# A hybrid attention and FFN kernel: TensorE takes the score tiles and the transposes of two units at a time

**Trace summary.** How to read it: one execution, slowest core, us unless ns; L and a number is a source line. 1 busy time by engine, 2 the same in 40 slices (tenths; PEclk the granted TensorE clock), 3 DMA queues, 4 the chain that set the end, 5 groups by cost and what they waited for, 6 DMA issues and landing times.

```text
span 1266.6 us, 21241 instructions
## 1 busy us (share of the span) xinstructions
PE 1118.8 (88%) x6552; PEld 783.9 (62%) x6552; DVE 889.5 (70%) x1662; ACT 842.5 (67%) x1989; POOL 441.2 (35%) x280
## 2 busy tenths in 40 slices
PE   2126899898999989899999999999999999999997
PEld 1124567566656756666676666766676676667674
DVE  6997988979788888975665566665655665565542
ACT  1104777676767777686776768677777777677774
POOL 7662847657473756711111111111111111111100
PEclk7556999999999999999999999999999999999999
DMA  3003323232333223223332333233332322333330
GB/s 116 0 0 84 84 61 81 68 83 50 74 83 83 66 58 83 66 65 78 84 72 58 77 83 77 56 83 91 76 70 70 83 72 60 91 84 92 84 92 9
DMA packets 56942, 90.07 MB, mean 71 GB/s; under 512 B 8648, under 2 KB 14800, under 8 KB 56912
## 3 DMA queue, kind: packets, MB, share of 16 engines
q1 hardware_dynamic: 56912, 89.70, 30.2%
HBM read 3.68 MB, written 2.10 MB: 5 GB/s over the span
## 4 chain that ended last, share of the span: by engine, by line
PE 67%; DVE 19%; ACT 6%; issue 6%; DVEq 0%; DMA 0%; POOL 0%; SPq 0%; ACTq 0%; POOLq 0%
PE heads_out L1279 17%; PE turned L1261 13%; PE scores L1253 8%; PE scores L1254 7%; DVE s_o L953 4%; PE misc L1207 4%; PE misc L1209 3%; PE misc L1208 3%; PE side L1315 3%; DVE neg_max L865 3%; ACT probs L659 3%; DVE a_s L918 2%; DVE f_xn L812 2%; PE side L1292 2%; PE misc L1231 1%
## 5 line engine op out<-in xcount | busy, mean ns | idle before, releaser
L865 DVE TENSOR_REDUCE neg_max<-scores 128x1 f32<-128x512 f32 x512 | 347.4, 681 | 268.4 <-PE scores L1254 267.5
L659 ACT ACTIVATE probs<-scores,neg_max 128x512 f32<-128x512 f32 x512 | 355.8, 695 | 101.3 <-DVE neg_max L865 99.5
L665 ACT ACTIVATE probs_t<-turned 128x512 f32<-128x512 f32 x512 | 308.1, 602 | 146.2 <-PE turned L1261 145.0
L1261 PE MATMUL turned<-ident,probs 128*128 128x128 f32 x2048 | 309.7, 274 | 16.1 <-ACT probs L659 15.7
L1261 PEld LDWEIGHTS turned<-ident,probs 128*128 128x128 f32 x2048 | 248.1, 141 | 80.5 <-ACT probs L659 31.6
L1253 PE MATMUL scores<-k_lo,q_rows 128*128 128x512 f32 x512 | 256.5, 501 | 5.8 <-DMA k_twice<-k_hi 5.8
L1279 PE MATMUL heads_out<-probs_t,v_sb 128*64 128x512 f32 x1024 | 236.7, 605 | 0.7 <-ACT probs_t L665 0.7
L531 POOL TENSOR_TENSOR scale_w<-gate,recip 128x512 f32<-128x512 f32 x64 | 67.1, 1048 | 423.6 <-DVE recip L870 423.6
L1254 PE MATMUL scores<-k_twice,q_rows 128*128 128x512 f32 x512 | 203.5, 398 | 0.0
L1279 PEld LDWEIGHTS heads_out<-probs_t,v_sb 128*64 128x64 f32 x1024 | 68.4, 138 | 128.8 <-issue 127.9
L404 POOL TENSOR_TENSOR a_prod<-a_p,s_qkv 128x2048 f32<-128x2048 f32 x27 | 124.7, 4617 | 57.5 <-ACT a_p L685 27.2
(11 more groups left out here) (149 smaller groups left out, 1507.5 us busy)
## 6 DMA issues: line engine op xcount, KB each, us to landing
q_rows<-q_hi SPq DMA_DIRECT2D x128, 256.0 KB, 3.8
k_twice<-k_hi SPq DMA_DIRECT2D x256, 128.0 KB, 2.9
q_rows<-q_lo SPq DMA_DIRECT2D x128, 128.0 KB, 3.7
out_dram<-x_all SPq DMA_DIRECT2D x8, 256.0 KB, 2.4
probs_t<-in_L_ffn_Wkv_dram SPq DMA_DIRECT2D x1, 512.0 KB
x_all<-in_L_attn_a_x_dram SPq DMA_DIRECT2D x1, 256.0 KB, 2.7
probs_t<-in_L_ffn_Wq_dram SPq DMA_DIRECT2D x1, 256.0 KB
wo<-in_L_ffn_Wo_dram SPq DMA_DIRECT2D x1, 256.0 KB
```

The costliest lines, as they stand in the source:

```text
L659: nc.scalar.activation(probs[:, u % 4, :], scores[u % 3][:, :], ACT.Exp, bias=neg_max[:, u:u + 1], accum_out=row_sum[:, u:u + 1]).then_inc ...
L665: nc.scalar.activation(probs_t[:, h % 4, :, t * P:(t + 1) * P], turned[u % 2][:, :].rearrange("p (c q) -> p c q", c=NT), ACT.Copy)\
L865: nc.vector.tensor_reduce(neg_max[:, u:u + 1], scores[u % 3][:, :], AX.X, ALU.max, negate=True)\
L1261: last = nc.tensor.transpose(tile_of(turned[u % 2], c), probs[:, u % 4, c * P:(c + 1) * P], ident[:, :])
```

**Timings so far.**

| what | before |
|---|---|
| median of 3 runs | 1266.92 us (1265.01 to 1267.16) |
| profiled execution: its own time, its span | 1268.3 us, 1266.6 us |
| mean granted TensorE clock | 0.960 |
| TensorE matmul busy | 1118.8 us, 88% |
| VectorE busy | 889.5 us, 70% |
| ScalarE busy | 842.5 us, 67% |
| GpSimd busy | 441.2 us, 35% |
| 700 to 840 us: TensorE, ScalarE, VectorE busy | 134.75, 100.71, 83.38 us of 140 |
| q_lo, k_lo subtraction on VectorE (L843) | 690 ns |
| s_qkv copy on ScalarE (L675) at 778.54 us | 0.54 us |

**Task.**

```python
x = x + attn_a(layernorm(x))      # 16 heads of 8, softmax over the heads of one position
x = x + ffn(layernorm(x))
x = x + attn_b(layernorm(x))      # linear attention over buckets of 64 positions
x = x + ffn(layernorm(x))

def ffn(x):                       # 8 heads of 64, 512 x 512 scores per head
    s = sigmoid(x @ Ws); gate = s where among the top 3 of 8, else 0
    q, k, v = heads(x @ Wq), heads(x @ Wkv)
    attn = softmax(q * 64**-0.5 @ k.T)
    proj = einsum('bhtd,hde->bhte', attn @ v, Wo) + bo
    return einsum('bhte,bth->bte', proj, gate)
```

**Change tried.**

```diff
             def scores_step(n, u):
                 h, t = u // NT, u % NT
                 p, a = h // 2, h % 2
+                if u % 2 and u > 1:
+                    pe.wait_ge(exp_done, n * UNITS + (u - 2))
                 if u % PAIR == 0:
...
             def period(phase, n, layer, m):
                 for u in range(UNITS):
-                    if u + 2 < UNITS:
-                        scores_step(n, u + 2)
-                    if u in MISC_SLOTS and runs(phase, MISC_SLOTS[u]):
-                        misc_step(phase, n, MISC_SLOTS[u])
-                    turn_step(phase, n, u)
-                    if u + 2 >= UNITS and phase != "last":
-                        scores_step(n + 1, u + 2 - UNITS)
+                    if u % 2 == 0:
+                        for k in (u, u + 1):
+                            if k in MISC_SLOTS and runs(phase, MISC_SLOTS[k]):
+                                misc_step(phase, n, MISC_SLOTS[k])
+                            if k + 2 < UNITS:
+                                scores_step(n, k + 2)
+                        turn_step(phase, n, u)
+                        turn_step(phase, n, u + 1)
+                        if u + 2 >= UNITS and phase != "last":
+                            scores_step(n + 1, 0)
+                            scores_step(n + 1, 1)
                     if u in WO_SLOTS and phase != "first":
```

**Outcome.** The kernel now needs 16.3% more time.

| what | before | after |
|---|---|---|
| median of 4 runs | 1266.9 us (1265.01 to 1267.16) | 1472.44 us (1469.77 to 1475.85) |
| ratio | | 1.1628, 95% interval 1.1596 to 1.1659 |
| span of the profiled execution | 1266.6 us | 1474.1 us |
| mean granted TensorE clock | 0.960 | 0.935 |

A forecast was written before the change was run, and what follows sets the result against it. TensorE was taken as the bound on average, 88% busy, with ScalarE nearly level. Misc-bank waits of 10.7 us a period made 170 us in sixteen, taken as 145, giving 1412 us, range 1325 to 1465.

The forecast's parts named there:

- TensorE's stream gains nothing from the order: Per pair on TensorE, two score tiles and eight transposes take about 1.8 us in either order.
- The rival: Odd score tile not starting behind transposes saves 0.1 us in each of 256 pairs: 1241 us; chance of faster 0.06.
- pairing as such costs nothing: Paired score tiles and transposes: about 1.8 us of TensorE in either order, with no loss charged for the pairing.
- the sum: Units 6 to 11 take 18.3 us against 11.1; with units 0, 1, 16, 17, 10.7 us a period, 170 in sixteen.
- five of sixteen pairs have a misc product in both units: In five of sixteen pairs the second misc product stands ahead of both transposes and waits for ScalarE's read of the first.
- The 1.8 us a period charged to units 0 and 1: Loss at the pair of units 0 and 1, about 1.8 us a period; units 16 and 17 were charged the same.
- hardly any pair but those with two products pays: Losses were charged to pairs with two misc products, and to units 10 and 11, 4.7 us long, waiting for q_lo.
- The 7 us a period for units 4 to 11: Stretch from unit 5's transposes: 7.1, 6.5 and 4.7 us for three pairs, together 18.3 against 11.1 before.
- The discount from 170 to 145 us: Whole-kernel loss cut from 170 to 145 us, as some is made good where TensorE's own work was already late.

**Why the prediction had the direction right and the loss too small.**

The kernel took 1472.4 us, where 1412 us were predicted with a range to 1465. The main cause of the 205 us is that misc products were moved ahead of the transposes of their pair. The misc bank is single, so such a product waits until ScalarE or VectorE has read the one before it; the transposes queue behind it on TensorE, and ScalarE, in its fixed order, then waits for the transposes. With the odd units' misc products put back behind the transposes and all else as changed, the kernel took 1330.0 us: 142 us of the 205. Hoisted alone, without pairing, they cost 144 us. The misc products' waits for readers of their bank went from 40.6 to 155.4 us with the change. A second misc bank was not tried; that the bank holds the products back is read from these waits.

- **That TensorE's stream gains nothing from the order** was right. In the trace of the kernel after, score tiles start at 919.18 and 919.64, the eight transposes at 920.10, and the product behind them at 920.98: 1.80 us a pair, against twice 0.31 + 0.24 + 0.35 = 0.90 before (766.45, 766.76, 767.00 and 767.35). The rival, a saving of 0.1 us a pair, was wrong: with the score tiles alone paired the kernel took 1307.8 us, not 1241.
- **That pairing as such costs nothing** failed; the sum had no term for it, and it cost 63 us. Paired score tiles alone cost 41 us: a score tile ahead of the transposes holds them until its bank is free (17.6 us of waits for the exponential), and TensorE waits 150 times instead of 78, each time with a restart. Pairing the transposes and the side work too, with the even misc product ahead of its score tile and the odd one behind both transposes, brings it to 63 us, and the transposes then wait 57.1 us for the exponential instead of 15.7. How those 22 us divide was not tried.
- **That five of sixteen pairs have a misc product in both units** was a misreading, and the list of slots given with the change has the same slip: k1 stands at unit 2, as the kernel's own code says, not at unit 1. Four pairs have two. The 1.8 us a period charged to units 0 and 1 had no ground. The stretch around them (from unit 27's value product to unit 3's) did grow by 1.7 us, but 1.3 of that is there with the score tiles alone paired.
- **That hardly any pair but those with two products pays** failed too. The four products at units 5, 7, 9 and 17 account for 74 us, five whose pair has no other misc product for 38, and the logits for 31. A hoisted product can wait for a read that belongs to the pair before it, as scale1 does for k_lo: 1.7 us at 930.92 in the trace after. Of these six products the sum had only the one at unit 11, which costs 0.52 us a period or 8 us: from unit 3's value product to unit 11's the kernel took 20.50 us with these five hoisted and 19.98 with none. It left out the other five, about 61 us.
- **The 7 us a period for units 4 to 11** was too high: 5.3 measured, from 18.92 to 24.18, pairing included. Between the transposes of units 5 and 11 lie 16.4 us after (977.26 to 993.63) against 18.3 summed: 6.2, 5.7 and 4.4 us for the three pairs, not 7.1, 6.5 and 4.7. The sum put the read of the product of unit 6 at 4.95 us behind unit 5's transposes; it ended at 981.11, 3.85 us behind them. It had added mean durations of ScalarE, 3.0 us a pair, but the operations overlap, as the kernel before shows:

```profile
768.02 0.61 ACT L665 ACTIVATE probs_t<-turned 128x512 f32<-128x512 f32 x1
...
768.50 0.71 ACT L659 ACTIVATE probs<-scores,neg_max 128x512 f32<-128x512 f32 x1
...
769.07 0.23 ACT L659 ACTIVATION_READ_ACCUMULATOR probs<-scores,neg_max 128x1 f32 x1
769.16 0.62 ACT L643 ACTIVATE k_hi<-misc 128x512 fp32r<-128x512 f32 x1
```

A unit takes 1.14 us back to back (768.02 to 769.16), so 2.3 us a pair. In the kernel after, the ten operations of ScalarE from 976.85 to 981.11 have durations of 5.44 us in sum and take 4.26, about the 1.1 us by which the read came earlier. The Trainium skill, "ScalarE: Activation LUTs", section "What ACT_TABLE_LOAD costs", says that back-to-back ACTIVATEs overlap by about 93 ns. Here the overlap is somewhat larger, 0.13 us between the copy and the exponential and 0.14 between the exponential and the read of its sum, and the measured figure is the one to use.

- **The clock** had no term. At its lower level of 1.2 GHz TensorE spent (1 - 0.935) x 2 x 1474.1 = 192 us instead of (1 - 0.960) x 2 x 1266.6 = 101. Half of the 91 us more, 45, is the most that this can have cost, and it is part of the 67 us by which TensorE's busy time grew. Restarts are another part: the view of waits lists 214 waits of TensorE instead of 78, and at an estimated 0.26 us of busy time each (0.10 by which the second product starts later, 0.16 by which the last one before the wait ends alone) 136 more make 35 us. The Trainium skill, "TensorE: Matmul & The Clock Gate", section "Terms", puts the penalty at the throttled time times the share of pulses held back, a half here; the trace agrees for the work itself, as eight transposes took 1.91 us in a stretch at the lower level and 1.03 outside it. With the logits alone hoisted, 31 us were lost; between the profiled executions, 37 us apart, TensorE's idle time grew by 16 us and its busy time by 21, so the 52 us more at the lower level cost at most 21.
- **The discount from 170 to 145 us** had no row behind it, and it went the wrong way. Without it the time would have been 1437, inside the range but still 35 us short. That even this sum came so near is luck: the products that it charged 170 us to cost 74 + 8 = 82 us when they alone are moved ahead, and what it left out cost 63 us for pairing and 61 us for the other hoisted products.

**What to carry to other kernels.**

When a product is moved ahead on an in-order engine, ask what it waits for, and then which engine lives on the work now queued behind it; a single-buffered bank between two in-order engines makes the wait go round. Pairing alone is not free either: two score tiles back to back, whose stream costs the same in any order, cost 41 us here, about half of it because the second one held back the transposes behind it until its bank was free, and the rest by estimate because TensorE stopped and restarted more often. And check an engine's pitch from start to start in the timeline before summing mean durations: here 1.14 us a unit where the mean durations add up to 1.5.

**What the runs showed of the hardware that was not expected.**

TensorE's clock fell behind a wait of 0.93 us and a run of narrow products. In the windows of the kernel after, 941 to 944 us hold that wait and the twelve 8-column products of the logits; in the next 3 us the granted clock is 0.53 of full, the lower level for nearly all of them, and it is back at 1.00 after that. The columns are the window, its length, the busy time and count of PE, PEld, DVE, ACT and POOL, the granted clock, DMA share and GB/s.

```profile
941.00:944.00 3.00, 2.19 (x15) 1.89 (x16) 2.72 (x6) 1.18 (x4) 1.38 (x3) 0.90 0.00 0
944.00:947.00 3.00, 2.89 (x13) 2.50 (x12) 1.11 (x3) 1.94 (x6) 0.13 (x1) 0.53 0.00 0
947.00:950.00 3.00, 3.00 (x24) 2.33 (x22) 1.89 (x3) 2.19 (x5) 1.37 (x2) 1.00 0.13 28
```

In the timeline of the same kernel the eight transposes there took 1.91 us where the next pair's took 1.03:

```profile
941.80 0.27 PE L1207 MATMUL misc<-ws_lo,xt_hi 128*128 128x8 f32 x1 [0.93 <-DVE xt_lo L835]
...
943.97 1.91 PE L1263 MATMUL turned<-ident,probs 128*128 128x128 f32 x8
...
948.34 1.03 PE L1263 MATMUL turned<-ident,probs 128*128 128x128 f32 x8
```

In the kernel before the same twelve products ran from 818.65 to 819.90 without a wait ahead of them, and the windows from 816 to 820 and from 820 to 823 us have a clock of 1.00. After the first period, the trace of the kernel after has a stretch at the lower level at or right behind these products in 14 of 15 periods (the wait is 0.93 to 2.18 us there), the kernel before in none. With the logits alone hoisted it is 9 of 15, and with all odd misc products behind the transposes, where no wait stands directly ahead of them, still 4 of 15. So the clock can fall without that wait, and does not fall each time with it; which of wait and narrow products does how much was not tried apart.
